# Value bias folded into centred projection weights, and two pairs of the last rounding shared with ScalarE

**Profile.** How to read it: one execution, slowest core, us unless ns; L and a number is a source line. 1 busy time by engine, 2 the same in 40 slices (tenths; PEclk the granted TensorE clock), 3 DMA queues, 4 the chain that set the end, 5 groups by cost and what they waited for, 6 DMA issues and landing times.

```text
span 102.1 us, 2055 instructions
## 1 busy us (share of the span) xinstructions
PE 91.7 (90%) x674; PEld 81.2 (79%) x674; DVE 81.9 (80%) x298; ACT 64.2 (63%) x149; POOL 44.7 (44%) x58
## 2 busy tenths in 40 slices
PE   5983998899999999999999999999999999947870
PEld 2551695799999999999999999999899964546650
DVE  4588478388879969987996999489994999799950
ACT  3504789884884878597397859968827334435540
POOL 1085438416069537916953891880725033000000
PEclk9999999999999999999999999999999999999999
DMA  2950032140051014005101100300000000003484
GB/s 51 333 148 0 0 72 76 44 112 1 0 98 50 0 45 112 0 0 114 40 3 37 37 0 0 74 6 0 3 0 0 6 0 3 0 0 102 127 229 133
DMA packets 6492, 5.25 MB, mean 51 GB/s; under 512 B 849, under 2 KB 6353, under 8 KB 6482
## 3 DMA queue, kind: packets, MB, share of 16 engines
q1 hardware_dynamic: 6064, 4.93, 18.4%
q10 hardware_dynamic: 418, 0.20, 0.7%
HBM read 2.30 MB, written 1.51 MB: 37 GB/s over the span
## 4 chain that ended last, share of the span: by engine, by line
PE 73%; DVE 14%; issue 3%; ACT 3%; DMA 3%; DVEq 0%
PE bank L440 14%; PE bank L466 10%; PE bank L309 8%; PE bank L311 8%; PE bank L310 7%; PE bank L392 6%; PE bank L341 5%; PE bank L408 4%; DVE summed L997 4%; DMA wtok<-tok_w 3%; PE bank L425 3%; PE bank L361 2%; PE bank L495 2%; DVE coarse L991 2%; PE bank L461 1%
## 5 line engine op out<-in xcount | busy, mean ns | idle before, releaser
L440 PE MATMUL bank<-kern,vv 92*128 92x92 f32 x128 | 15.5, 274 | 0.0
L662 POOL TENSOR_TENSOR pcos<-base,con 128x368 f32<-128x368 f32 x8 | 7.8, 971 | 17.1 <-ACT base L526 17.1
L440 PEld LDWEIGHTS bank<-kern,vv 92*128 92x128 f32 x128 | 14.9, 192 | 0.3 <-issue 0.2
L526 ACT ACTIVATE uT<-bank,col 128x368 f32<-128x368 f32 x16 | 8.3, 563 | 8.6 <-PE bank L311 8.5
L680 POOL TENSOR_TENSOR rr<-powin,expo 128x3 f32<-128x3 f32 x8 | 7.2, 901 | 11.4 <-DVE powin L831 11.3
L466 PE MATMUL bank<-wo,prod 128*128 128x128 f32 x96 | 12.0, 275 | 0.0
L466 PEld LDWEIGHTS bank<-wo,prod 128*128 128x128 f32 x96 | 11.8, 191 | 0.0
L572 ACT ACTIVATE xn<-bank,nmrx,rxg 128x128 f32<-128x128 f32 x24 | 9.2, 457 | 3.8 <-DVE nmrx L875 3.8
L671 POOL TENSOR_TENSOR psin<-bswp,con 128x368 f32<-128x368 f32 x8 | 7.9, 987 | 4.9 <-DMA bswp<-base 4.8
L687 POOL TENSOR_SCALAR yn<-h,rr,nmr 128x128 f32<-128x128 f32 x18 | 9.3, 527 | 1.1 <-DVE nmr L836 0.6
L700 POOL TENSOR_TENSOR rr<-powin,expo 128x6 f32<-128x6 f32 x7 | 9.2, 1320 | 1.2 <-DVE powin L899 1.2
(11 more groups left out here) (116 smaller groups left out, 231.8 us busy)
## 6 DMA issues: line engine op xcount, KB each, us to landing
xT<-patches SPq DMA_DIRECT2D x8, 184.0 KB, 2.6
bswp<-base SPq DMA_DIRECT2D x14, 92.0 KB, 2.1
out<-h SPq DMA_DIRECT2D x7, 128.0 KB, 1.9
wuv<-uv_t SPq DMA_DIRECT2D x1, 320.0 KB, 3.1
out<-h SPq DMA_DIRECT2D x1, 224.0 KB, 2.6
out<-h SPq DMA_DIRECT2D x2, 112.0 KB, 2.3
con<-consts SPq DMA_DIRECT2D x1, 156.0 KB, 3.5
wo<-o_t SPq DMA_DIRECT2D x1, 128.0 KB, 3.1
```

The source lines that it names most:

```text
L440: last = mm(per_batch(kv_ps[c], b), vv[g.par][:, b, c * 128:(c + 1) * 128], per_batch(kern[g.par], b), start=True, stop=True)
L526: run(to, src, ACT.Silu, **kw).then_inc(silu_done, 1)
```

**Timings so far.**

| | before |
|---|---|
| time, median of 3 | 104.21 us |
| profiled execution: time / span | 104.14 / 102.1 us |
| TensorE products busy | 91.7 us, 90% |
| VectorE busy | 81.9 us, 80% |
| ScalarE busy | 64.2 us, 63% |
| GpSimd busy | 44.7 us, 44% |
| chain that ended last | PE 73%, DVE 14%, issue 3%, ACT 3%, DMA 3% |
| granted TensorE clock | 1.00 |
| stretch 36.02 to 44.85 us (one step) | PE 8.83, DVE 7.98, ACT 6.71, POOL 5.65 us busy |

**Computes.**

```python
h = patches(x) @ W + b                       # 32 sequences x 92 tokens, 128 features
n = layernorm(h)
xn = n / maximum(norm(n) * 128 ** -0.5, 1e-5) * ln_g
act = silu(xn @ uv_w.T + uv_b)               # 640 columns: u 256, v 256, base 128
q, k = rope(base * gamma + beta)             # two rows of gamma and beta
kern = square(relu((q @ k.T + w_bias[idx]) / 128 ** 0.5))
h = h + (u * (kern @ v)) @ o_w.T + o_b + n
y = layernorm(h)
s = 448 / max(abs(y))                        # one maximum over all tokens
out = h + fp8(y * s) @ fp8(w * t) / (s * t)  # rounded to float8_e4m3, t = 448 / max(abs(w))
```

**Modification.** The weights are no longer used as loaded. TensorE multiplies them with a matrix `centring` (identity minus 1/128, each row scaled by `ln_g`) and adds the bias row times 1/128; ScalarE and VectorE split the result out of PSUM in three parts (base, v, u). The transposed `xn` gets 1 added to every element, so that the products with the weights yield the bias. L408, the biases of the silus, and the gain operations on VectorE go. Fillers become 5, 1 and 1. In the last rounding, the magnitude and the scaled value of pairs 1 and 2 are made by ScalarE.

```diff
-FILL = (5, 6, 6)
+FILL = (5, 1, 1)
...
+        UV_PART = ((2 * E, 2 * E + D), (E, 2 * E), (0, E))
+        def centred_ps(i):
+            return (ring[0], kv_ps[0], so_ps)[i][:, 0:UV_PART[i][1] - UV_PART[i][0]]
...
+            def centre(i):
+                lo, hi = UV_PART[i]
+                mm(centred_ps(i), centring[:, :], wuv[:, lo:hi], start=True, stop=False)
+                mm(centred_ps(i), unit[:, :], uvb[:, lo:hi], start=False, stop=True).then_inc(centred, 1)
...
+                if k.n == FIRST:
+                    pe.wait_ge(uv_in, 16)
+                    pe.wait_ge(uvb_in, 16)
+                    pe.wait_ge(unit_ready, 1)
+                    pe.wait_ge(centring_ready, 1)
+                    centre(0)
+                if k.n == -2:
+                    centre(1)
...
                         ps = ring_use(g, 1 + half)
-                        mm(ps[0:S, :].rearrange("p (b e) -> p b e", b=2), ones2[:, 0:S],
-                           row2[:, R_VB:R_VB + E].unsqueeze(1).to_broadcast([128, 2, E]), start=True, stop=False)
...
                     if g.c == 0:
+                        centre(2)
                         keep_clock(kv_ps[1], FILL[2])
...
-            act.wait_ge(uv_in, 16)
-            run(wuvh[:, :], wuv[:, :], ACT.Copy).then_inc(wuvh_ready, 1)
+            def high_weights(i):
+                lo, hi = UV_PART[i]
+                act.wait_ge(centred, i + 1)
+                run(wuvh[:, lo:hi], centred_ps(i), ACT.Copy).then_inc(wuvh_ready, 1)
...
-                    run(xnTh[g.par][:, :], tr_ps[:, 0:T], ACT.Copy).then_inc(xnT_ready, 1)
+                    run(xnTh[g.par][:, :], tr_ps[:, 0:T], ACT.Identity, bias=1.0).then_inc(xnT_ready, 1)
...
-                if k.n < G - 1:
+                if k.n in (2, 3):
                     magnitudes(k + -2)
...
+            def magnitude_and_scaled(q):
+                y = yT[:, q * 2 * T:(q + 1) * 2 * T]
+                act.wait_ge(yT_ready, 2 * q + 2)
+                act.wait_ge(scales_ready, 1)
+                run(coarse[q][:, :], y, ACT.Abs, scale=xmag[:, 7:8]).then_inc(split_coarse, 1)
+                run(scaled[q][:, :], y, ACT.Copy, scale=xmag[:, 2:3]).then_inc(scaled_ready, 1)
...
-            nc.gpsimd.tensor_tensor(wuvl[:, :], wuv[:, :], wuvh[:, :].bitcast(F32), ALU.subtract).then_inc(wuvl_ready, 1)
             pool.wait_ge(con_in, 16)
+            pool.wait_ge(col_in, 16)
+            nc.gpsimd.tensor_scalar(centring[:, :], ident, -1.0 / D, col[:, C_LNG:C_LNG + 1],
+                                    ALU.add, ALU.mult).then_inc(centring_ready, 1)
...
+            def low_weights(i):
+                lo, hi = UV_PART[i]
+                dve.wait_ge(wuvh_ready, i + 1)
+                v.tensor_tensor(wuvl[:, lo:hi], centred_ps(i), wuvh[:, lo:hi].bitcast(F32),
+                                ALU.subtract).then_inc(wuvl_ready, 1)
...
-                    v.tensor_scalar(rxg[:, :], rr1[g.par][:, NT:], col[:, C_LNG:C_LNG + 1], None, ALU.mult).then_inc(gain_ready, 1)
...
             for q in range(1, PAIRS - 1):
-                coarser(q)
-                sums(q, 0, 2 * T)
...
+                dve.wait_ge(split_coarse, q)
+                dve.wait_ge(scaled_ready, q)
+                v.scalar_tensor_tensor(summed[q][:, :], coarse[q][:, :], least, scaled[q][:, :],
+                                       ALU.max, ALU.subtract).then_inc(sum_done, 1)
+                dve.wait_ge(sum_done, q + 1)
+                for lo, hi in ((0, 2 * T),) if q < PAIRS - 2 else ((0, T), (T, 2 * T)):
+                    v.scalar_tensor_tensor(yq[q][:, lo:hi], coarse[q][:, lo:hi], least, summed[q][:, lo:hi],
+                                           ALU.max, ALU.subtract).then_inc(yq_ready, 1)
```

More of the change, by code:

```diff
@@ L50, with build @@
 R_B, R_OB, R_VB, NROW = 0, D, 2 * D, 2 * D + E
-FILL = (5, 6, 6)
+FILL = (5, 1, 1)
 K_ID, K_COS, K_SIN, NCONST = 0, D, D + S, D + 2 * S
-def build(nc, patches, tok_w, uv_t, o_t, ffn_w, cols, rows, bias_t, consts, out):
+def build(nc, patches, tok_w, uv_t, uv_b, o_t, ffn_w, cols, rows, bias_t, consts, out):
     ctx = ExitStack()
@@ L67, in build @@
         wuv = sb("wuv", [D, 2 * E + D])
+        centring, unit = sb("centring", [128, 128]), sb("unit", [1, 128])
+        uvb = sb("uvb", [1, 2 * E + D])
         wuvh, wuvl = sb("wuvh", [D, 2 * E + D], F32R), sb("wuvl", [D, 2 * E + D], F32R)
@@ L118, in build @@
         ra1 = [sb(f"ra1{p}", [128, NT]) for p in (0, 1)]
-        nmra = [sb(f"nmra{p}", [128, NT]) for p in (0, 1)]
-        rxg = sb("rxg", [128, NT])
-        nmrx = sb("nmrx", [128, NT])
+        nm1 = [sb(f"nm1{p}", [128, 2 * NT]) for p in (0, 1)]
         h2 = sb("h2", [128, G * NT * D])
@@ L134, in build @@
         summed = [sb(f"summed{q}", [128, 2 * T]) for q in range(PAIRS)]
+        scaled = [sb(f"scaled{q}", [128, 2 * T]) for q in range(PAIRS)]
         yq = [sb(f"yq{q}", [128, 2 * T]) for q in range(PAIRS)]
@@ L166, in build @@
             "cos_ready", "p_ready", "pow0_ready", "pow1_ready", "pow2_ready", "yn_ready")
-        raw1, mean1, guard1, powin1_ready, gain_ready, scale_ready, resid_ready, low_ready = sems(
-            "raw1", "mean1", "guard1", "powin1_ready", "gain_ready", "scale_ready", "resid_ready", "low_ready")
+        raw1, mean1, guard1, powin1_ready, scale_ready, resid_ready, low_ready = sems(
+            "raw1", "mean1", "guard1", "powin1_ready", "scale_ready", "resid_ready", "low_ready")
         half_ready, rope_ready, relu_ready, sum_ready, kern_ready, prod_ready = sems(
@@ L176, in build @@
             "xmax_part", "xmax_all", "shift_ready", "gain_out", "scales_ready")
-        yabs_ready, coarse_ready, sum_done, yq_ready = sems("yabs_ready", "coarse_ready", "sum_done", "yq_ready")
+        yabs_ready, split_coarse, scaled_ready, coarse_ready, sum_done, yq_ready = sems("yabs_ready", "split_coarse", "scaled_ready", "coarse_ready", "sum_done", "yq_ready")
         wout_ready = sem("wout_ready")
         ffn_ready, out_ready, last_ready, out_done = sems("ffn_ready", "out_ready", "last_ready", "out_done")
+        uvb_in, unit_ready, centring_ready, centred = sems("uvb_in", "unit_ready", "centring_ready", "centred")
         block = ctx.enter_context(nc.Block())
@@ L404, in step @@
                     if g.first():
-                        pe.wait_ge(rows_ready, 1)
+                        pe.wait_ge(wuvl_ready, 2)
                     for half in range(2):
                         ps = ring_use(g, 1 + half)
-                        mm(ps[0:S, :].rearrange("p (b e) -> p b e", b=2), ones2[:, 0:S],
-                           row2[:, R_VB:R_VB + E].unsqueeze(1).to_broadcast([128, 2, E]), start=True, stop=False)
                         for b2 in range(2):
@@ L413, in step @@
                             last = split_product(ps[0:S, b2 * E:(b2 + 1) * E], x, (wuvh[:, E:2 * E], wuvl[:, E:2 * E]),
-                                                 False, b2 == 1)
+                                                 b2 == 0, b2 == 1)
                         last.then_inc(ring_ready, 1)
@@ L449, in step @@
                 if g.there():
+                    if g.first():
+                        pe.wait_ge(wuvl_ready, 3)
                     for c in range(2):
@@ L456, in step @@
                         pe.wait_ge(wo_in, 16)
+                        pe.wait_ge(rows_ready, 1)
                     wait(pe, kern_ready, g.n + 1)
@@ L517, in _ @@
             act.dma_start(rowf[:, :], rows).then_inc(row_in, 16)
+            act.dma_start(uvb[:, :], uv_b).then_inc(uvb_in, 16)
             act.wait_ge(warm_ready, 1)
             run(warm[:, 1:2], warm[:, 0:1], ACT.Silu)
-            act.wait_ge(uv_in, 16)
-            run(wuvh[:, :], wuv[:, :], ACT.Copy).then_inc(wuvh_ready, 1)
+            def high_weights(i):
+                lo, hi = UV_PART[i]
+                act.wait_ge(centred, i + 1)
+                run(wuvh[:, lo:hi], centred_ps(i), ACT.Copy).then_inc(wuvh_ready, 1)
+            high_weights(0)
             def silu(g, j, to, src, **kw):
@@ L556, in step @@
                 if g.there():
-                    if g.c == 0:
-                        act.wait_ge(col_in, 16)
                     wait(act, p_ready, g.n - 1)
-                    silu(g, 0, base[g.par][:, :], ring[g.c % 2][:, 0:T], bias=col[:, C_BBASE:C_BBASE + 1])
+                    silu(g, 0, base[g.par][:, :], ring[g.c % 2][:, 0:T])
                 if g.last():
                     act.wait_ge(swp_ready, 1)
-                    run(bswp[g.par][:, :], scores_bank(g)[:, 0:T], ACT.Silu,
-                        bias=col[:, C_BBASES:C_BBASES + 1]).then_inc(swp_silu, 1)
+                    run(bswp[g.par][:, :], scores_bank(g)[:, 0:T], ACT.Silu).then_inc(swp_silu, 1)
                     transposed_output(k + -2)
@@ L572, in step @@
                         last = run(xn[g.par][:, j, :], h_ps[g.par][:, j * D:(j + 1) * D], ACT.Identity,
-                                   scale=rxg[:, j:j + 1], bias=nmrx[:, j:j + 1])
```

(62 more changed lines are left out.)

**Estimate beforehand.** The prediction took TensorE to bound the loop and VectorE the end. From 104.21 us it subtracted 2.7 (loop), 0.2 (ramp) and 0.7 (end) for 100.6 us, range 99.5 to 102.0.

**Outcome.** Slower: a run takes 2.6% more time than it did.

The changed kernel takes 107.43 us (median of four runs, 106.11 to 107.80) against 104.19 us before: ratio 1.0264, 95% interval 1.0198 to 1.033. The ratio is of three of the four runs, since the longest, 107.80 us, counts as slow. The kernel is slower; whether by as much as 2% the interval just leaves open. The profiled execution took 107.51 us, its span 105.6 us (before 104.14 and 102.1).

The account below looks back on a forecast made before the run.

Parts of the forecast that it names:

- a gain of 0.2 us: Ramp: six fillers (1.46 us) become one and a centring product of roughly equal length, one small operation goes; 0.2 us gained.
- The strongest way to slower: Ramp: fewer fillers and TensorE held behind the centring matrix lower the granted clock; about 106 us, slower given 0.05.
- The loop: Loop on TensorE: dropping sixteen bias products saves 3.7 us at most, 2.7 us counted after new waits.
- The room for the cut: Loop groups: squared kernel done at 48.13 us, L440 started at 48.59; 0.46 us of room against 0.47 taken.
- The end: End, on VectorE: ScalarE takes the coarse value's operation and scaling of two pairs; about 0.33 us each, 0.7 us together.

**Why the prediction was wrong.**

**The main cause: the products that took the fillers' place are half one-row products, and in the profiled run TensorE kept the slow pace, 256 columns in 0.21 us, until 20.3 us.** The prediction gave the ramp a gain of 0.2 us, since six fillers became one and a centring product of roughly the same length; the one-row product that adds the bias behind each centring product it left out. The ramp lost 5.47 us (the first loop step's token product went from 18.36 to 23.83 us). TensorE was kept busy, 6.30 of 6.30 us from 12.00 to 18.30: the centring products over 128 rows and the bias products over one row fill the time. But with the same bias products made over 128 rows, 127 of them zeros, the changed kernel took 101.47 us instead of 107.43, and the step stood at 17.78 us. And in the kernel before, with twelve of its fillers cut from 128 rows to one and nothing else touched, the time went from 104.28 to 108.32 us. Products of the same length were taken for an equal exchange, whatever their rows; that step failed.

Whether the fast pace comes early, by about 6 us, varied between the traces of the same code up to there (0.77 us for the first two centring products at 6.55 us, 0.46 us at 6.33 us with the fillers back), and that is decided before the first one-row product. What the one-row products change is what follows: in the profiled run of the changed kernel the fast pace came only at 20.3 us. In the run of 106.11 us the mean granted clock is 0.948. With the lower level at 0.50, that is about 11 of 104 us at it; since the column reads 1.00 where there is no record, and the first record is one of 1.00 in every trace, the clock most likely rose and fell again there, an estimate as above. With 128 rows all four runs were short, 101.12 to 101.99 us.

**The fillers were no ballast.** With 5, 1 and 1 fillers, the kernel before took 106.41 us, and its products were slow to about 16.6 us. Dropping them did no harm with full products instead: with the 128-row bias products the fillers stay at 5, 1 and 1, 256 columns take 0.12 us at 13 us, and the time is 101.47 us.

**The strongest way to slower was the one that came.** The prediction named it, a clock that falls in the ramp for want of fillers, at about 106 us, and gave slower 0.05. The size was nearly right (107.43 us), the reason was half right, the chance was far too small: the fillers were read as idle work, and what they did for the pace was not weighed. The other half of the reason, TensorE held behind the centring matrix, did not decide it: the wait was 0.97 us in the changed kernel and 1.10 us in the one with 128-row bias products, whose products kept the fast pace.

**The loop: right limit, wrong size.** Sixteen bias products of 0.23 us, 3.7 us at most, were cut to 2.7 us for a wait on the squared kernel of up to 0.1 us per group. The loop gained 0.69 us. The room for the cut was misread: 48.59 us, the time taken for the start of the products with the squared kernel, is where the chain ends the piece before them; the first of them stands at 48.43 us. With the kernel done at 48.13 us the room was 0.30 us, not 0.46. And after the change 0.14 us pass from the end of the kernel (44.49 us) to the first product (44.63 us), which the sum did not have. So that product comes 0.16 us sooner after the scores (2.53 instead of 2.69 us), where the bias products had taken 0.47. The sixteen products then need 0.07 us more up to the next one (1.78 instead of 1.71 us), with the first weights loaded 0.03 instead of 0.11 us ahead. What was missed is that TensorE, before, started these products and loaded their weights while it still worked on others (weights from 48.32, products from 48.43, the transposes of L425 until 48.59 us); behind the wait it did not. A step went from 8.90 to 8.75 us, and in the step traced above the chain from scores over VectorE and ScalarE to the squared kernel now bounds that part (2.53 us from the scores to the first product).

**The end: the mechanism right, the size a little low.** 0.7 us were forecast for the two pairs, 0.33 us each. VectorE needed 1.79 instead of 2.29 us per pair, 0.50 less: the coarse value with its gap, 0.43 us, went, the sum got 0.07 us shorter, and the difference did not get slower (0.92 against 0.93 us). ScalarE's two operations, 0.91 and 0.89 us, were done in time. The end of the change alone, put into the kernel before, took 103.41 us, 0.75 us less. That this meets 0.7 so closely is partly luck: the end of that kernel gained 1.00 us, and other parts of its run were 0.3 us longer.

**The sum of the rest.** With the fast pace from 6.70 us on, the whole change takes 101.47 us, 2.7 us less than before. By its trace the ramp gave 0.58 us of that (18.36 to 17.78), the loop 0.65 and the end with the stores 1.27. Against the predicted gain of 3.6 us the loop fell 2 us short, and the ramp and the end each brought some tenths more. The other 5.96 us, up to the measured 107.43, are the slow pace: the two traces differ by 6.05 us at the first loop step.

**What to carry to other kernels.**

Before fillers or any early product are exchanged for others, compare rows as well as columns. In this kernel bias products filled up with zeros from one row to 128 brought the first loop step from 23.83 to 17.78 us, and twelve fillers cut from 128 rows to one cost 4.04 us; numbers of rows between were not tried. Read TensorE's pace from products of known width (256 columns in 0.21 or 0.12 us here), not from the busy share or the clock column, which stood at 6.30 of 6.30 us and 1.00 at the slow pace. And a product taken off an engine that sets the pace gained here only up to the next operand that had to arrive (0.30 us of the 0.47), and less by what the start behind the wait came later than the operand (0.14 us) and by the load ahead that the wait took away (0.03 instead of 0.11 us). For such a room, take the start of the product's own row, not the start of its piece on the chain.

**What the runs showed of the hardware.**

- Twelve fillers of one row did for TensorE's pace not what twelve of 128 rows did. In the kernel before with the one-row fillers (108.32 us, all five runs from 107.94 to 109.04) TensorE was, in the profiled run, busy for 12.20 of 12.20 us from 7.80 to 20.00 us, and 256 columns took 0.21 us until 19.4 us, 0.12 us from 19.6 us. With the same fillers of 128 rows (104.28 us, seven runs from 104.10 to 104.49) 384 columns took 0.42 us at 6.44 us and 256 columns 0.12 us at 13.3 us in the profiled run. Both sets multiply zeros; only the number of rows differs.
- The clock column read 1.00 from 12.00 to 18.30 us in the changed kernel, where products of 256 columns took 0.21 us, later 0.12. The first clock record, one of 1.00, starts at 20.39 us there and at 4.78 us in the kernel before; at 5.30 us with 128-row bias products, at 5.71 us with the fillers back, 4.97 us with the end alone, 16.57 us with 5, 1 and 1 fillers and 19.57 us with one-row fillers. Ahead of it the column reads 1.00 in all seven.
- The early fast pace varied between runs of the same code up to there: the first two centring products took 0.77 us at 6.55 us in the changed kernel and 0.46 us at 6.33 us with the ten fillers put back.
- The kernel with the ten fillers put back into the change ran from 103.44 to 110.55 us without a change in the code; the kernel with 128-row bias products stayed within 101.12 to 101.99 us.
- ScalarE's silu of 128x368 got shorter when its bias stopped being a column: 563 ns before, 475 ns after, mean of sixteen; that of 92x512, without such a bias in both, stayed at 580 ns.
